# The first attention of a two-layer kernel, rewritten for pairs of heads

### What is the reference?

```python
kv_dca = (y_dca @ Wkv_dca + bkv_dca).reshape(b, DCA, 2, H, HD)
k_dca = _ln(kv_dca[:, :, 0], kn_dca_w, kn_dca_b)
v_dca = kv_dca[:, :, 1]
q = _ln((x @ Wq + bq).reshape(b, s1, H, HD), qn_w, qn_b)
kv = jnp.concatenate([y_main @ Wk + bk, y_main @ Wv + bv], axis=-1)
...
ctx = _attn(qT, k, v)            # softmax over 359 keys
ctx_dca = _attn(qT, k_dca, v_dca)   # softmax over 16 keys
return (ctx + ctx_dca) @ Wo + bo

x = x + _L0_xattn_ref(_layernorm(x, axis=-1), ctx_1024, ...)
x = x + _L0_ffn_ref(...)
x = x + _L1_xattn_ref(...)
x = x + _L1_ffn_ref(...)
```

### What does the change do?

The function for attention 0 is rewritten; the later blocks are not.

- The context rows are reordered by the host so that the 16 special rows come first; their keys and values come from products of their own, put into columns 0 to 15 of the keys on the way out of PSUM, and into rows 0 to 15 of the first value tile by a copy on ScalarE.
- Two heads are a unit. Their scores are two products over 32 rows each (`rows`), at different row positions of the array, into two banks. There is no zeroed copy of the queries.
- The 359 main probabilities stay unscaled; the 16 special ones are scaled by the ratio of the sums, and one multiplication scales the product with the values per four heads (`shares`, transposed from `spread_r`).
- The six bias rows arrive as one row each, are spread by products with a row of ones, and are copied out of six banks by ScalarE.
- Loads are in another order, and `Wkv_dca` is two loads. 8 warming products instead of 16.

```diff
-            sp.wait_ge(d_raw, 2)
-            for b in range(B):
-                sp.dma_start(vals[KR - ND:KR, b, KT - 1, :], vd[b * ND:(b + 1) * ND, :]).then_inc(vd_patch, 16)
-            act.dma_start(bias[:, 0:2 * D], A["a0_bias"][0:2 * D].partition_broadcast(P)).then_inc(first_in, 16)
+            act.dma_start(rows[:, :, :], A["a0_rows"]).then_inc(rows_at, 16)
...
+            def dca_values(b):
+                act.wait_ge(v_out, DCA_VALUES)
+                act.wait_ge(v_out, values_so_far(0, b))
+                act.activation(vals[0:ND, b, 0, :], dvals[32 * b:32 * b + ND, :], ACT.Copy).then_inc(dca_vals, 1)
+            def exp(k):
...
+                act.activation(dcas[:, k % 2, :, :], dcas[:, k % 2, :, :], ACT.Exp)
+                for j in range(2):
+                    h = 2 * (k % 2) + j
+                    ins = act.activation(probs[:, k % 2, j, main], sbank[0:S, h, main], ACT.Exp, bias=nmax[:, k % 2, 0, j:j + 1],
+                                         accum_out=sums[:, (k // 2) % 2, 0, h:h + 1])
+            def pt_taken(k):
...
+                if k % 2:
+                    if n >= 2:
+                        act.wait_ge(o_done, n - 1)
+                    act.activation(shares[:, n % 2, :], ptbank[0][:, KT * S:KT * S + S], ACT.Copy).then_inc(shares_out, 1)
+            for i, from_ in enumerate(BIAS_BANKS):
+                act.wait_ge(biases, i + 1)
+                act.activation(bias[:, i, :], from_, ACT.Copy).then_inc(bias_out, 1)
...
+            def max_(k):
+                dve.wait_ge(scores, k + 1)
+                link.mark(dve.tensor_reduce(nmax[:, k % 2, 1, :], pair_scores(k, dca), AXX, ALU.max, negate=True))
+                dve.tensor_reduce(nmax[:, k % 2, 0, :], pair_scores(k, main), AXX, ALU.max, negate=True)
+                link.wait()
+                dve.tensor_tensor(dcas[:, k % 2, :, :], pair_scores(k, dca), nmax[:, k % 2, 1, :].unsqueeze(2).broadcast_to([S, 2, ND]),
+                                  ALU.add).then_inc(maxes, 1)
+            def last_keys(k):
+                n, mine = (k // 2) % 2, in_group(k)
+                dve.wait_ge(exps, k + 1)
+                link(dve.tensor_reduce(sums[:, n, 1, mine], dcas[:, k % 2, :, :], AXX, ALU.add))
+                link(dve.reciprocal(rsum[:, n, :, mine], sums[:, n, :, mine]))
+                if k % 2:
+                    dve.tensor_copy(spread_r[:, n, :].rearrange("s (g d) -> s g d", g=G), rsum[:, n, 0, :].unsqueeze(2).broadcast_to([S, G, HD0]))
+                for j in range(2):
+                    h = 2 * (k % 2) + j
+                    ins = dve.tensor_scalar(probs[:, k % 2, j, dca], dcas[:, k % 2, j, :], rsum[:, n, 1, h:h + 1], sums[:, n, 0, h:h + 1], ALU.mult, ALU.mult)
...
+            def score(k):
...
+                if k >= 2:
+                    pe.wait_ge(exps, k - 1)
+                for j in range(2):
+                    h = 2 * (s % 2) + j
+                    rows = slice(HD0 * h, HD0 * h + HD0)
+                    ins = pe.matmul(sbank[0:S, h, 0:KV], qT[rows, c, :], keysT[rows, c, :], start=True, stop=True)
...
+            keep_warm(pe, ptbank[1], ident, WARM)
+            broadcast_biases()
...
+            for k in range(PAIRS):
+                if k + 1 < PAIRS:
+                    score(k + 1)
+                if k:
+                    pt(k - 1)
+                if k % 2 and k >= 3:
+                    pv((k - 3) // 2)
...
```

More of the change, by code:

```diff
@@ L153, in phase_attention0 @@
     SCALE = float(HD0) ** -0.5
[L154 to L157, removed]
+    PAIRS, HP = B * H // 2, H // 2
+    GROUPS = B * NG
+    WARM = 8
+    K0, K1, K2, QU, DK = range(5)
+    ORDER = [(K0, 0), (K1, 0), (DK, 0), (K2, 0), (QU, 0)] + [(u, b) for b in range(1, B) for u in (K0, K1, QU, K2)]
+    KEY_UNITS = (K0, K1, K2)
+    FIRST = KR - ND
+    DROWS = 32 * (B - 1) + ND
+    KB, BQ, DKB, VB, DVB, BO = range(6)
+    CTX_LOADS = 16 * 2
     with ExitStack() as ctx:
@@ new lines, in phase_attention0 @@
+        rows = vals[0:1, :, :, :].rearrange("p b t d -> p (b t) d")
+        probs, probsT = sb("probs", [S, 2, 2, KV]), sb("probsT", [KR, 2, KT, G, S])
+        dcas = sb("dcas", [S, 2, 2, ND])
+        nmax, sums, rsum = sb("nmax", [S, 2, 2, 2]), sb("sums", [S, 2, 2, G]), sb("rsum", [S, 2, 2, G])
+        spread_r = sb("spread_r", [S, 2, G * HD0])
+        shares, oT = sb("shares", [P, 2, S]), sb("oT", [P, NG, S])
+        sbank = ctx.enter_context(nc.psum_tensor("a0_s", [P, 4, 512], FP32))
+        ptbank, mbank, obank = [bank("pt0"), bank("pt1")], bank("m"), bank("o")
@@ new lines, in phase_attention0 @@
+        ctxT = pre.ctxT[0]
+        x_in, w_k, w_q, w_dk, w_v, w_dv, w_o = (sem(n) for n in ("x_in", "w_k", "w_q", "w_dk", "w_v", "w_dv", "w_o"))
+        rows_at, set_ = sem("rows_at"), sem("set")
+        biases, bias_out = sem("biases"), sem("bias_out")
+        k_mm, v_mm, q_mm = (sem(n) for n in ("k_mm", "v_mm", "q_mm"))
+        k_out, v_out, dca_vals = (sem(n) for n in ("k_out", "v_out", "dca_vals"))
+        row_steps, xnT_out = sem("row_steps"), sem("xnT_out")
+        centred = sem("centred")
@@ new lines, in phase_attention0 @@
+        squared, msqs, rooted, inverted, normed = (sem(n) for n in ("squared", "msqs", "rooted", "inverted", "normed"))
+        trs, keys_out, chunk_out = sem("trs"), sem("keys_out"), sem("chunk_out")
+        scores, maxes, exps, ready, pts = (sem(n) for n in ("scores", "maxes", "exps", "ready", "pts"))
+        pt_out, shares_out = [sem("pt_out0"), sem("pt_out1")], sem("shares_out")
+        pvs, o_done, wos, x_done = (sem(n) for n in ("pvs", "o_done", "wos", "x_done"))
+        xn_ready = sem("xn_ready")
@@ L220, in act_takes, with nth @@
[L220 to L232, removed]
+        unit_rows = {K0: FIRST, K1: KR, K2: KR, QU: S, DK: DROWS}
+        def nth(u, b):
+            return ORDER.index((u, b)) + 1
@@ new lines, in keys_so_far, with values_so_far, tokens_so_far, chunks_so_far @@
+        def keys_so_far(t, b):
+            return KT * b + t + 1
+        def values_so_far(t, b):
+            return t + 1 if b == 0 else KT * b + t + 2
+        DCA_VALUES = KT + 1
+        def tokens_so_far(b):
+            return (NG + 1) * b + 1
+        def chunks_so_far(c, b):
+            return (NG + 1) * b + c + 2
+        def row_unit(u, b):
+            return 1 if u == DK else b + 2
+        def raw_at(u, b):
+            return 2 * row_unit(u, b) - 1
+        def cen_at(u, b):
+            return 2 * row_unit(u, b)
@@ new lines, in chunk_bank, with by_head, spread, pair_scores @@
+        def chunk_bank(c, b):
+            return mbank if b else (ptbank + [mbank, obank])[c]
+        def by_head(wide):
+            return wide.rearrange("p (h d) -> p h d", h=H)
+        def spread(small, used):
+            return small.unsqueeze(2).broadcast_to([used, H, HD0])
+        def pair_scores(k, cols):
+            return sbank[0:S, 2 * (k % 2):2 * (k % 2) + 2, cols]
+        def in_group(k):
+            return slice(2 * (k % 2), 2 * (k % 2) + 2)
+        main, dca = slice(ND, KV), slice(0, ND)
@@ L283, in queries @@
[L283 to L287, removed]
-            tnorm.root_of(pool, 0)
[L290 to L293, removed]
@@ L294, in _ @@
-            pool.wait_ge(w_o, 32)
-            for b in range(B):
[L297 to L306, removed]
@@ L309, in _ @@
-            for n, ((rows, hi, lo), arrived, g) in enumerate(((pre.wk, pre.wk_in, 0), (pre.wq, pre.wq_in, 0), (pre.wk, pre.wk_in, 1))):
+                    pool.wait_ge(msqs, n)
+                    pool.wait_ge(trs, chunks_so_far(NG - 1, b - 1))
+                    pool.tensor_tensor(rstd[0:used, u, :], msq[0:used, u, :], neg_half[0:used, :].broadcast_to([used, H]), ALU.pow).then_inc(rooted, 1)
+                    pool.wait_ge(rooted, n)
+                else:
+                    pool.wait_ge(inverted, n)
@@ new lines, in normalise @@
+                pool.tensor_tensor(by_head(outs[u]), by_head(cen[0:used, u, :]), spread(rstd[0:used, u, :], used), ALU.mult).then_inc(normed, 1)
+            pool.memset(ones[:, :], 1.0).then_inc(set_, 1)
+            pool.memset(eps[:, :], QK_EPS).then_inc(set_, 1)
+            tnorm.root_of(pool, 0)
+            for u in (K0, K1, DK, K2, QU):
+                normalise(u, 0)
+            for b in range(1, B):
+                tnorm.root_of(pool, b)
+                for u in (K0, K1, QU, K2):
+                    normalise(u, b)
@@ L310, in _ @@
+            pool.wait_ge(bias_out, 6)
+            for b in range(B):
+                pool.wait_ge(xn_ready, b + 1)
+                pool.tensor_tensor(x_all[:, b, :], x_all[:, b, :], bias[0:S, BO, :], ALU.add).then_inc(normed, 1)
+            for n, ((loaded, hi, lo), arrived, g) in enumerate(((pre.wk, pre.wk_in, 0), (pre.wq, pre.wq_in, 0), (pre.wk, pre.wk_in, 1))):
                 pool.wait_ge(arrived[g], 16)
-                pool.tensor_copy(hi[:, g, :, :].bitcast(FP32R), rows[:, g, :, :]).then_inc(kq_hi, 1)
@@ new lines, in _ @@
+            root(K1)
```

(281 more changed lines are left out.)

508 lines of the change are left out of this document (134 added, 374 removed).

### What did one profiled run look like?

One profiled execution on the slowest core, in us unless ns is written; L12 is line 12 of the kernel. 1 busy time (PEld: TensorE's weight loads), 2 busy tenths in 40 slices (PEclk: granted clock), 3 DMA queues, 4 the chain that ended last, 5 costly groups with the idle time before them and its releaser, 6 DMA issues. The chain is left out here.

```text
span 410.8 us, 6170 instructions; the slowest of 8 cores (400.0 to 410.8 us)
## 1 busy us (share of the span) xinstructions
PE 357.6 (87%) x2095; PEld 274.7 (67%) x2095; DVE 271.6 (66%) x634; ACT 202.0 (49%) x695; POOL 122.7 (30%) x149
## 2 busy tenths in 40 slices
PE   6899839886987999889999999999887878699996
PEld 5324424452455766778788878888776667699974
DVE  1677915979975785876866587667546169598610
ACT  1126611792573683966756676565434162286400
POOL 1034470559203463432222323223022066200000
PEclk9699968996999999999999999999998999699999
DMA  6989940000000001900531030103079162000001
GB/s 166 307 236 269 187 79 0 2 2 0 1 2 1 2 1 34 253 22 0 145 113 52 2 103 2 51 2 102 4 203 319 79 187 89 0 2 2 1 3 43
DMA packets 17171, 31.48 MB, mean 77 GB/s; under 512 B 4722, under 2 KB 5234, under 8 KB 17140
## 3 DMA queue, kind: packets, MB, share of 16 engines
q1 hardware_dynamic: 16372, 30.13, 26.2%
q10 hardware_dynamic: 768, 0.95, 1.0%
HBM read 30.56 MB, written 0.46 MB: 76 GB/s over the span
## 5 line engine op out<-in xcount | busy, mean ns | idle before, releaser
L932 POOL TENSOR_TENSOR a_msq<-a_msq,a_eps 125x4 f32<-125x4 f32 (+1 forms) x32 | 13.1, 411 | 95.1 <-ACT a_squares L959 95.0
L959 ACT ACTIVATE a_squares<-a_proj 125x128 bf16<-125x128 f32 (+1 forms) x112 | 29.7, 292 | 10.5 <-PE a_proj L1294 10.4
L934 POOL TENSOR_TENSOR a_root<-a_msq,neg_half 125x4 f32<-125x4 f32 (+1 forms) x32 | 33.8, 1057 | 2.5
L652 PEld LDWEIGHTS a_pt<-ident,a_probs 112*125 112x125 f32 x96 | 14.3, 194 | 24.8 <-DVE a_probs L563 21.5
L1135 DVE TENSOR_TENSOR a_probsT_lo<-a_pt,a_probsT_hi 125x336 fp32r<-125x336 f32 x31 | 15.5, 500 | 22.5 <-ACT a_probsT_hi L990 22.5
L990 ACT ACTIVATE a_probsT_hi<-a_pt 125x336 fp32r<-125x336 f32 x31 | 14.5, 469 | 28.9 <-PE a_m L1294 23.5
L652 PE MATMUL a_pt<-ident,a_probs 112*125 112x112 f32 x96 | 17.6, 294 | 9.6 <-DVE a_probs L563 6.7
L1104 DVE TENSOR_TENSOR a_kn<-a_proj,a_root 125x512 f32<-125x512 f32 (+1 forms) x28 | 19.3, 689 | 8.8 <-POOL a_root L934 8.7
L959 ACT ACTIVATION_READ_ACCUMULATOR a_squares<-a_proj 125x1 f32 (+1 forms) x112 | 24.8, 224 | 0.0
L562 DVE TENSOR_SCALAR a_probs<-a_probs,a_rsum 112x359 f32<-112x359 f32 x32 | 21.7, 677 | 1.1
L981 ACT ACTIVATE a_probs<-a_s,a_nmax 112x375 f32<-112x375 f32 x32 | 19.1, 596 | 4.0 <-DVE a_nmax L1123 4.0
(11 more groups left out here) (398 smaller groups left out, 1162.4 us busy)
## 6 DMA issues: line engine op xcount, KB each, us to landing
pre_wq_loaded<-in_L_xattn_Wq SPq DMA_DIRECT2D x4, 1024.0 KB, 11.9
a_wo_loaded<-in_L_xattn_Wo SPq DMA_DIRECT2D x4, 1024.0 KB, 9.1
pre_late_w_gate_loaded<-in_L_ffn_W_gate SPq DMA_DIRECT2D x1, 2752.0 KB, 16.0
pre_late_w_up_loaded<-in_L_ffn_W_up SPq DMA_DIRECT2D x1, 2752.0 KB, 22.9
f_w_down_loaded<-in_L_ffn_W_down SPq DMA_DIRECT2D x1, 2560.0 KB, 10.9
pre_wk_loaded<-in_L_xattn_Wk SPq DMA_DIRECT2D x4, 512.0 KB, 8.9
a_wv<-in_L_xattn_Wv SPq DMA_DIRECT2D x4, 512.0 KB, 5.2
a_wq<-in_L_xattn_Wq SPq DMA_DIRECT2D x1, 1024.0 KB, 13.5
```

What stands on the lines that cost most here:

```text
L652: ins = pe.transpose(ptbank[0:KR, t * S:(t + 1) * S], probs[:, h % 4, t * KR:(t + 1) * KR], ident[0:S, 0:S])
L934: pool.tensor_tensor(root[0:rows, m % 4, :], msq[0:rows, m % 4, :], neg_half[0:rows, :].broadcast_to([rows, G]), ALU.pow).then_inc(roots, 1)
L959: ins = act.activation(squares[0:rows, m % 4, cols], unit_bank(m)[0:rows, cols], ACT.Square, scale=SCALE, accum_out=msq[0:rows, m % 4, j:j ...
```

### How long did it take before?

| | |
|---|---|
| time, median of 3 | 411.01 us |
| profiled execution: span of its slowest core (5) | 410.8 us |
| spans of the 8 cores | 400.0 to 410.8 us |
| TensorE busy, whole span | 357.6 us (87%) |
| VectorE / ScalarE / GpSimd busy | 271.6 / 202.0 / 122.7 us |
| DMA moved | 31.48 MB |

### What was expected?

The prediction took the change to act only on the first 128 us, attention 0's 32 heads taking about 89 us, with everything after untouched. Gains of 9, 10 and 4 us made 23 us: 388 us, range 379 to 399.

### Faster or slower?

New time over old: 1.0621, so slower.

The changed kernel takes 436.32 us (median of 5 runs, 435.28 to 442.89) where the kernel before takes 411.01: ratio 1.0621, 95% interval 1.0569 to 1.0674. Slower by about 25 us, and outside the forecast range.

A forecast was written before the change was run, and what follows sets the result against it.

The forecast's parts named there:

- The hole of 6.83 us for the special value rows: Attention 0, product with the values: its wait for a DMA copy of 16 rows goes, as ScalarE copies; gain 9 us.
- The loop, 70 us instead of 80 without the hole: Attention 0, sixteen pairs of heads: 48 us, plus about 16 of work ahead and 6 of stalls; gain 10 us.
- 6 us on stalls: Attention 0, sixteen pairs of heads: allowance for engines waiting, added to 48 us of pairs and about 16 of work ahead.
- Two score products side by side: Attention 0, scores: two row-tiled products side by side replace 0.48 us a head, and GpSimd's masked queries vanish.
- The 0.48 us of the forecast: Attention 0, scores: the time a head that the prediction read from the profile of the kernel before.
- The front, a gain of 4 us: Start of the kernel: 1.2 MB of spread biases leave a busy DMA, special keys no longer come last; gain 4 us.
- The way to the other side: Attention 0: row-tiled products and sparser work keep TensorE at its lower clock, 30 us more, 418 us; slower 0.05 in all.
- the 0.68 us a head that the forecast read for the scaling: Attention 0, VectorE scaling probabilities: 0.68 us a head, plus 0.35 on 16 columns; one product per group now scales.

### Why was the prediction wrong?

The main cause of the 25 us is the order of VectorE's work within a pair of heads. TensorE's transposes of a pair wait for VectorE's small operations on the pair's 16 special keys. In the changed kernel these stand behind VectorE's work ahead for the next batch row, which waits for a product that TensorE issues only after the transposes of the pair before. So the engines take turns. With the small operations put ahead of that work, everything else kept, the kernel took 413.6 us instead of 436.3, and its ratio to the kernel before went from 1.062 to 0.999. TensorE's wait for the small operations went from 19.2 to 2.5 us.

The second cause is the granted clock. Score products over 32 rows leave TensorE at the lower of its two levels for much of the loop. Giving the old kernel such scores, with no other change, lowered its grant from 0.93 to 0.75 and cost about 10 and 13 us (423.6 and 427.0 against a median of 413.8). Giving the changed kernel scores over all 128 rows (without the zeroing of the other heads' queries that they would need) raised the grant from 0.72 to 0.94 and brought it from 1.062 to 1.033 of the kernel before, with most of the waits still there (17.5 us). The two do not add: the loop, from the first exponential to the last residual sum, falls from 106.0 us to 82.8 with the order alone, to 89.6 with full rows alone, and to about 77 with both (four cores, on another chip). So the 32-row scores cost 16 us of the loop while the engines take turns and about 6 us once they do not: a slow TensorE costs most where every pair waits for it.

The forecast, step by step:

- *The hole of 6.83 us for the special value rows, and the low clock behind it, given 9 us.* The wait is gone (the products with the values now wait 0.6 us in all). But the low clock came back from elsewhere, for longer: the grant of the loop fell from 0.93 to 0.72. What the 9 us were worth by themselves was not measured.
- *The loop, 70 us instead of 80 without the hole.* This is the step that failed. The sum counted what each engine does in a pair (VectorE about 3 us) and put 6 us on stalls, with no reason given for the 6. Of VectorE's work the counts were good: maxima 0.90 us a pair, small operations 1.5, eviction 0.5. What was not looked at is in which order each engine takes them. The loop took 106.0 us, 6.6 us a pair, though VectorE was busy for only 58.9 of the 114 us from 44 to 158 us; the order alone accounts for 23 us of it. TensorE, of which the sum said that it needs a little less than VectorE, was busy for 90.0 of these 114 us, at a mean grant of 0.71: the sum took it at its upper clock.
- *Two score products side by side.* They do run side by side: 0.89 us for a pair at the upper clock, where one head took 0.79 before. (In the old kernel a single product over 32 rows took 0.88.) The 0.48 us of the forecast was the mean of one record, and a head has two that overlap. The Trainium skill, TensorEngine Tiling (Array Packing), Key Properties, says that tiles at different positions run in parallel; the trace agrees, with 0.89 us instead of twice 0.79. So this term was a gain in TensorE's own time, and what it did to the clock more than took it back: with full-row scores the changed kernel was faster, 426.2 us.
- *The front, a gain of 4 us.* It became a loss of 6.4 us (first exponential at 45.7 instead of 39.3 us). The six products that spread the biases took 10.5 us at the lower clock, and with biases by DMA again the first exponential came 4.4 us earlier, though the time fell by no more than the noise (ratio 1.054 to the kernel before, 1.048 to 1.060, after 1.062). About 2 us stay: the first exponential follows the first scores by some 4 us where it was 1.5, since ScalarE evicts the last two chunks of keys in between.
- *The way to the other side: row-tiled products keep TensorE at its lower clock, 418 us.* It was named as the strongest way and it happened: 10 us in the changed kernel, 10 to 13 in the old one, and with the new order only a difference that one run does not resolve (413.6 us, and 410.0 with full rows on another chip). The forecast gave slower 0.05 in all, and the larger cause was not on the list.

Also the bound was too good: with the new order, full-row scores and the old biases together the kernel took 407.9 and 408.3 us, not 388, and that without the zeroing. Its loop of 78 us has 16 longer pairs of scores in it and a stop that the forecast did not count, told below; its first exponential starts at 43.1 us. No kernel here has the new order, 32-row scores and the upper clock together.

### What carries over to other kernels?

Before summing what engines do per step, write down each engine's order within the step and follow one round: if A's item waits for B's item that stands behind B's own wait for A, the step costs the sum and not the maximum. Put the item that another engine waits for ahead of the one that waits. When a change makes products smaller, look for what keeps TensorE's grant up in the rows, and test it alone: here one line in the old kernel did.

### What did the runs show of the hardware?

- The grant can fall with TensorE busy. With 32-row scores in the old kernel, TensorE was busy 29.07 of 30 us (70 to 100 us) at a mean grant of 0.69; with 128 rows, 23.57 of 30 us at 0.93. The Trainium skill, TensorE: Matmul & The Clock Gate, HAM oscillation, puts such losses down to gaps in which TensorE idles; here the kernel with fewer gaps had the lower clock, and the measurement decides.
- The clock row of a profile's page can read full where the clock is low. The page shows 9 (full) over the first 40 us of the changed kernel, but the six one-row products took 10.5 us, 0.88 us for each of their 12 records of 512 columns, and four records of 512 columns for the keys took 2.90 us at 23.07 and 1.98 at 27.75: durations told that the clock was low until about 25 us.
- Some of VectorE's operations can stand still while GpSimd works. With the new order alone, in the timeline of GpSimd and VectorE:
```profile
83.99 5.59 DVE L522 TENSOR_SCALAR a_probs<-a_dcas,a_rsum,a_sums 112x16 f32<-112x16 f32 x2
84.07 4.50 POOL L323 TENSOR_TENSOR pre_kq_wq_lo<-pre_wq_loaded,pre_kq_wq_hi 128x2048 fp32r<-128x2048 f32 x1
88.51 1.04 POOL L321 CAST pre_kq_wk_hi<-pre_wk_loaded 128x1024 fp32r<-128x1024 f32 x1
...
95.61 0.49 DVE L522 TENSOR_SCALAR a_probs<-a_dcas,a_rsum,a_sums 112x16 f32<-112x16 f32 x2
```
Two operations on 16 columns took 5.59 us beside a GpSimd subtraction of 4.50 us and the conversion of 1.04 us behind it, and 0.49 us without. The kernel before has the same stop elsewhere:
```profile
97.75 4.50 POOL L313 TENSOR_TENSOR pre_kq_wq_lo<-pre_wq_loaded,pre_kq_wq_hi 128x2048 fp32r<-128x2048 f32 x1
98.51 3.96 DVE L562 TENSOR_SCALAR a_probs<-a_probs,a_rsum 112x359 f32<-112x359 f32 x1
```
The median of these 32 scalings is 0.41 us. So the 0.68 us a head that the forecast read for the scaling is a mean with such stops in it, and removing the scaling gave back less work than it seemed; the stops moved to other operations. Taking them away was not tried.
